# A graph layer with 16 experts: residual rows rebuilt at the output projection, gate-bias products behind the expert loop, paced expert loads

## What was changed

The base is no longer made early and stored: when the neighbour sums are done, x (again from its input) and the stored xn are loaded in five groups, GpSimd adds them, and VectorE adds the biases and then the projected tile. The ten products of the gates with b2 and their additions come after the expert loop; only the gate transposes stay ahead of it. ScalarE starts two expert loads instead of eight; nine (3 to 8 and 12 to 14) are started by GpSimd, two at first and one more each time that one has landed.

```diff
-            sp.wait_ge(base_ready, NT)
-            sp.dma_start(base_rows.rearrange("(t p) d -> p t d", p=P), xr[:, :, :]).then_inc(base_stored, 16)
...
-            sp.wait_ge(rst_ready, NT)
-            sp.dma_start(xr[:, :, :], base_rows.rearrange("(t p) d -> p t d", p=P)).then_inc(base_in, 16)
+            sp.wait_ge(neigh_ps, NT)
+            xn_v = xn_rows.rearrange("(t p) d -> p t d", p=P)
+            for i in range(LN_GROUPS):
+                if i == LN_GROUPS - 1:
+                    sp.wait_ge(xpad_ready, 2)
+                    sp.dma_start(xr[0:LAST, NT - 1, :], x[(NT - 1) * P:N, :]).then_inc(base_in[i], 16)
+                tiles_of_x(i, base_in[i])
+                sp.dma_start(xn[:, 2 * i:2 * i + 2, :], xn_v[:, 2 * i:2 * i + 2, :]).then_inc(base_in[i], 16)
...
-            for e in (12, 13, 14):
-                expert(e)
...
-            for t in range(NT):
-                pool.wait_ge(xn_ready, t + 1)
-                link(pool.tensor_tensor(xr[:, t, :], xr[:, t, :], xn[:, t, :], ALU.add))
-                link(pool.tensor_tensor(xr[:, t, :], xr[:, t, :], bias_b2[:, :], ALU.add))
-                pool.sem_inc(base_ready, 1)
+            pool.sem_inc(bias_ready, 1)
...
+            pool.wait_ge(rst_ready, NT)
+            link(pool.memset(xr[96:P, NT - 1, :], 0.0))
+            pool.sem_inc(xpad_ready, 1)
+            for t in range(NT):
+                r = rows(t)
+                pool.wait_ge(base_in[t // 2], 48 if t // 2 == LN_GROUPS - 1 else 32)
+                pool.tensor_tensor(xr[0:r, t, :], xr[0:r, t, :], xn[0:r, t, :], ALU.add).then_inc(base_ready, 1)
...
+            pool.wait_ge(xg_in[1], 16)
+            pool.wait_ge(mix_ps, NT)
+            late = [3, 4, 5, 6, 7, 8, 12, 13, 14]
+
+            def load_next():
+                e = late.pop(0)
+                pool.dma_start(arena[:, expert_at(e):expert_at(e) + EW], ew[e]).then_inc(ew_in[e], 16)
+
+            load_next()
+            load_next()
             for e in range(EXP):
                 pool.wait_ge(ew_in[e], 16)
                 pool.sem_inc(w_ready, 1)
+                if e >= 3 and late:
+                    load_next()
...
-                    if g == HIGH_FROM:
-                        act.wait_ge(base_stored, 16)
-                        act.wait_ge(xn_stored, 16)
                     t = g - HIGH_FROM
+                    act.wait_ge(xn_ready, t + 1)
...
-            for e in range(1, 9):
+            for e in range(1, 3):
                 act.dma_start(arena[:, expert_at(e):expert_at(e) + EW], ew[e]).then_inc(ew_in[e], 16)
...
+                    dve.wait_ge(xn_stored, 16)
+                    dve.wait_ge(xnt_ps, t + 1)
                     dve.wait_ge(xn_hi_ready, t + 1)
...
-                dve.wait_ge(base_in, 16)
+                dve.wait_ge(base_ready, t + 1)
+                if t == 0:
+                    dve.wait_ge(bias_ready, 1)
+                link(dve.tensor_tensor(xr[0:r, t, :], xr[0:r, t, :], bias_b2[0:r, :], ALU.add))
                 dve.wait_ge(out_ps, t + 1)
...
-            for t in range(NT):
-                r = rows(t)
-                dve.wait_ge(gb_ps, t + 1)
-                dve.tensor_tensor(xr[0:r, t, :], xr[0:r, t, :], bank[2 + t % 2][0:r, :], ALU.add).then_inc(gb_added, 1)
...
             for t in range(NT):
                 r = rows(t)
+                dve.wait_ge(gb_ps, t + 1)
+                link(dve.tensor_tensor(xr[0:r, t, :], xr[0:r, t, :], bank[2 + t % 2][0:r, :], ALU.add))
+                dve.sem_inc(gb_added, 1)
                 dve.wait_ge(yg_in[t], 32)
...
-                for t in tiles:
-                    r = rows(t)
-                    pe.wait_ge(gt_saved, t + 1)
-                    if t >= 2:
-                        pe.wait_ge(gb_added, t - 1)
-                    pe.matmul(bank[2 + t % 2][0:r, :], gates_t[:, t * P:t * P + r], b2_sb[:, :],
-                              start=True, stop=True).then_inc(gb_ps, 1)
...
+            for f in range(len(FC_TILES) - 1):
+                turn_gates(f)
             pe.wait_ge(x2_ready, NT)
             for a in range(2):
                 pe.wait_ge(xg_in[a], 16)
                 turn_rows(a)
+            turn_gates(len(FC_TILES) - 1)
+            pe.wait_ge(gt_saved, NT)
...
+            pe.wait_ge(b2_in, 16)
+            for t in range(NT):
+                r = rows(t)
+                if t >= 2:
+                    pe.wait_ge(gb_added, t - 1)
+                pe.matmul(bank[2 + t % 2][0:r, :], gates_t[:, t * P:t * P + r], b2_sb[:, :],
+                          start=True, stop=True).then_inc(gb_ps, 1)
```

More of the change, by code:

```diff
@@ L77, in layer @@
     xn_rows = nc.dram_tensor("xn_rows", [NT * P, D], f32, kind="Internal").ap()
-    base_rows = nc.dram_tensor("base_rows", [NT * P, D], f32, kind="Internal").ap()
     xs = nc.dram_tensor("slots", [XS_ROWS, D], f32, kind="Internal").ap()
@@ L253, in layer @@
             sem(s) for s in ("xpad_ready", "zeros_ready", "pool_chain", "consts_ready"))
-        base_ready = sem("base_ready")
+        base_ready, bias_ready = sem("base_ready"), sem("bias_ready")
         dve_chain, var_ready, std_ready, xn_ready = (sem(s) for s in ("dve_chain", "var_ready", "std_ready", "xn_ready"))
@@ L262, in layer @@
         spare_ready, spare_used, spare_in = sem("spare_ready"), sem("spare_used"), sem("spare_in")
-        xn_stored, base_stored, base_in, xn_hi_ready, xn_lo_ready = (
-            sem(n) for n in ("xn_stored", "base_stored", "base_in", "xn_hi_ready", "xn_lo_ready"))
+        xn_stored, xn_hi_ready, xn_lo_ready = (sem(n) for n in ("xn_stored", "xn_hi_ready", "xn_lo_ready"))
+        base_in = [sem(f"base_in{i}") for i in range(LN_GROUPS)]
         spare_chain, spare_waited = sem("spare_chain"), sem("spare_waited")
@@ L355, in _, with tiles_of_x @@
             xv = x[0:(NT - 1) * P, :].rearrange("(t p) d -> p t d", p=P)
-            def tiles_of_x(i):
+            def tiles_of_x(i, landed):
                 sp.dma_start(xr[:, 2 * i:min(2 * i + 2, NT - 1), :],
-                             xv[:, 2 * i:min(2 * i + 2, NT - 1), :]).then_inc(x_in[i], 16)
+                             xv[:, 2 * i:min(2 * i + 2, NT - 1), :]).then_inc(landed, 16)
             def columns_of_w(i, landed):
                 sp.dma_start(w_qkv[:, (i + 1) % 3, :, :], wqkv[:, :, i * D:(i + 1) * D]).then_inc(landed, 16)
-            tiles_of_x(0)
-            tiles_of_x(1)
-            tiles_of_x(2)
+            tiles_of_x(0, x_in[0])
+            tiles_of_x(1, x_in[1])
+            tiles_of_x(2, x_in[2])
             columns_of_w(1, wk_in)
-            tiles_of_x(3)
+            tiles_of_x(3, x_in[3])
             columns_of_w(0, wq_in)
-            tiles_of_x(4)
+            tiles_of_x(4, x_in[4])
             sp.wait_ge(xpad_ready, 1)
@@ L711, in _ @@
             act.wait_ge(mix_ps, NT)
-            for e in range(1, 9):
+            for e in range(1, 3):
                 act.dma_start(arena[:, expert_at(e):expert_at(e) + EW], ew[e]).then_inc(ew_in[e], 16)
             exponents(len(FC_TILES) - 1)
-            for t in range(NT):
-                act.wait_ge(gt_ps, t + 1)
-                act.activation(gates_t[:, t * P:(t + 1) * P], bank[t % 2][0:EXP, 0:P], copy).then_inc(gt_saved, 1)
+            for tiles in FC_TILES[:-1]:
+                for t in tiles:
+                    act.wait_ge(gt_ps, t + 1)
+                    act.activation(gates_t[:, t * P:(t + 1) * P], bank[t % 2][0:EXP, 0:P], copy).then_inc(gt_saved, 1)
             for a in range(2):
@@ L723, in _ @@
                                copy).then_inc(xgt_saved[a], 1)
+            for t in FC_TILES[-1]:
+                act.wait_ge(gt_ps, t + 1)
+                act.activation(gates_t[:, t * P:(t + 1) * P], bank[t % 2][0:EXP, 0:P], copy).then_inc(gt_saved, 1)
             act.wait_ge(eb1_in, 16)
@@ L1322, in _ @@
             ranks(len(FC_TILES) - 1)
-            pe.wait_ge(b2_in, 16)
-            for f, tiles in enumerate(FC_TILES):
-                pe.wait_ge(gates_ready, f + 1)
-                for t in tiles:
-                    if t >= 2:
-                        pe.wait_ge(gt_saved, t - 1)
-                    pe.transpose(bank[t % 2][0:EXP, 0:P], gates[:, t, :], ident[:, :]).then_inc(gt_ps, 1)
-                for t in tiles:
-                    r = rows(t)
-                    pe.wait_ge(gt_saved, t + 1)
-                    if t >= 2:
-                        pe.wait_ge(gb_added, t - 1)
-                    pe.matmul(bank[2 + t % 2][0:r, :], gates_t[:, t * P:t * P + r], b2_sb[:, :],
-                              start=True, stop=True).then_inc(gb_ps, 1)
             def turn_rows(a):
@@ L1343, in turn_rows, with turn_gates @@
                 ins.then_inc(xgt_ps[a], 1)
+            def turn_gates(f):
+                pe.wait_ge(gates_ready, f + 1)
+                for t in FC_TILES[f]:
+                    if t >= 2:
+                        pe.wait_ge(gt_saved, t - 1)
```

(3 more changed lines are left out.)

## The computation

```python
xn = layernorm(x)
neigh = segment_sum(xn[src], dst, 1250)
gnn = relu(((1 + eps) * xn + neigh) @ W1 + b1) @ W2 + b2 + xn
mix = (relu(q k^T * scale) v per head) @ W_out.T + b_out     # q, k, v from xn
x = x + gnn + mix
xt = layernorm(x)
probs = softmax(xt @ router_w.T + router_b)
gates = top-2 of probs, zero elsewhere
x = x + sum over e of gates[:, e] * (gelu(xt @ w1[e].T + b1[e]) @ w2[e].T + b2[e])
```

## The kernel as it stood

| what | value |
|---|---|
| median of 3 runs | 813.71 us |
| the profiled execution: its own time, its span | 813.19 us, 811.4 us |
| busy: TensorE (PE), VectorE (DVE), ScalarE (ACT), GpSimd (POOL) | 722.5, 441.4, 221.3, 133.8 us |
| chain that ended last, share of the span | PE 81%, DVE 9%, POOL 3%, DMA 3% |
| expert loads `arena<-in_ew`, 1 MB: SyncE x8, ScalarE x8, median to landing | 11.3 us, 14.3 us |
| gather of a slot tile `arena<-slots`, 256 KB, x32, median to landing | 2.7 us |
| GpSimd's additions to the base, L492 and L493, x10 each, mean | 1.287 us, 1.332 us |
| GpSimd's own direct DMA starts, busy on the engine | 0.5 to 0.8 us each |
| one tile of the output projection on TensorE (80 matmuls in 34.53 us, eight a tile) | 3.45 us |

### Profiler output for the unedited kernel

How to read it: one execution, slowest core, us unless ns; L and a number is a source line. 1 busy time by engine, 2 the same in 40 slices (tenths; PEclk the granted TensorE clock), 3 DMA queues, 4 the chain that set the end, 5 groups by cost and what they waited for, 6 DMA issues and landing times.

```text
span 811.4 us, 11860 instructions
## 1 busy us (share of the span) xinstructions
PE 722.5 (89%) x3591; PEld 438.2 (54%) x3592; DVE 441.4 (54%) x1350; ACT 221.3 (27%) x456; POOL 133.8 (16%) x191
## 2 busy tenths in 40 slices
PE   4878889999999999999999999999995899999900
PEld 2444444455555555555555457778882367667600
DVE  5945665358788787697742233343556333332324
ACT  2212211133232232232332033233341033434400
POOL 8945334000000000000000000020212000000054
PEclk9899999999999999999999999999997589999955
DMA  9530000060634706173376500010238564343367
GB/s 293 164 130 0 1 0 2 0 241 35 259 113 161 266 10 260 74 253 135 140 271 228 213 0 1 1 64 15 79 133 321 239 250 137 105 138 121 116 186 233
DMA packets 48769, 109.34 MB, mean 135 GB/s; under 512 B 6700, under 2 KB 6716, under 8 KB 46272
## 3 DMA queue, kind: packets, MB, share of 16 engines
q1 hardware_dynamic: 43936, 89.03, 30.5%
q0 software_dynamic: 3616, 11.17, 4.4%
q10 hardware_dynamic: 1152, 8.39, 2.6%
HBM read 44.79 MB, written 63.78 MB: 134 GB/s over the span
## 4 chain that ended last, share of the span: by engine, by line
PE 81%; DVE 9%; POOL 3%; issue 3%; DMA 3%; ACT 1%; SPq 0%; POOLq 0%; DVEq 0%
PE bank L1208 11%; PE bank L1191 10%; PE bank L1299 8%; PE bank L1245 7%; PE bank L1360 7%; PE bank L1090 7%; PE bank L1127 6%; PE bank L1373 6%; PE bank L1159 5%; PE bank L1170 4%; PE bank L1230 4%; POOL arena L598 2%; PE bank L1336 2%; DMA arena<-in_x 2%; PE bank L1342 2%
## 5 line engine op out<-in xcount | busy, mean ns | idle before, releaser
L843 DVE TENSOR_SCALAR arena<-iota,arena 125x128 f16<-125x128 f16 x392 | 113.2, 289 | 43.8 <-PE bank L1090 32.5
L845 DVE TENSOR_SCALAR arena<-iota,arena 125x320 f16<-125x320 f16 x392 | 120.3, 307 | 0.0
L674 ACT ACTIVATE arena<-bank 128x416 f32<-128x416 f32 (+1 forms) x120 | 62.2, 518 | 155.1 <-PE bank L1191 152.1
L873 DVE TENSOR_SCALAR arena<-bank 128x416 f32<-128x416 f32 (+1 forms) x120 | 69.0, 591 | 61.8 <-PE bank L1191 61.6
L1208 PE MATMUL bank<-arena 128*64 128x416 f32 (+1 forms) x480 | 97.2, 525 | 0.4 <-DVE arena L873 0.4
L1159 PE MATMUL bank<-arena 128*128 128x416 f32 (+1 forms) x192 | 81.8, 579 | 3.2 <-DMA arena<-in_wqkv 1.9
L1090 PE MATMUL bank<-arena 125*128 125x320 f16 x392 | 72.1, 302 | 8.6 <-DVE arena L845 8.4
L1299 PE MATMUL bank<-arena 128*128 128x384 f32 (+2 forms) x256 | 70.3, 430 | 0.0
L1360 PEld LDWEIGHTS bank<-arena 128*128 128x128 f32 x448 | 52.8, 197 | 17.1 <-issue 15.7
L1360 PE MATMUL bank<-arena 128*128 128x128 f32 x448 | 55.1, 283 | 6.3 <-issue 5.3
L1159 PEld LDWEIGHTS bank<-arena 128*128 128x128 f32 x192 | 40.3, 217 | 35.5 <-issue 33.0
(11 more groups left out here) (210 smaller groups left out, 1033.3 us busy)
## 6 DMA issues: line engine op xcount, KB each, us to landing
slots<-arena SPq DMA_DIRECT2D x6, 5376.0 KB, 17.1
slots<-arena SPq DMA_DIRECT2D x2, 5120.0 KB, 16.6
arena<-in_ew SPq DMA_DIRECT2D x8, 1024.0 KB, 11.3
arena<-in_ew ACTq DMA_DIRECT2D x8, 1024.0 KB, 14.3
arena<-slots SPq DMA_DIRECT2D x32, 256.0 KB, 2.7
slots<-arena SPq DMA_DIRECT2D x28, 256.0 KB, 2.0
arena<-in_gw SPq DMA_DIRECT2D x2, 2048.0 KB, 10.2
arena<-in_wqkv SPq DMA_DIRECT2D x3, 1024.0 KB, 15.7
```

Source lines behind the costliest of these rows:

```text
L674: act.activation(probs[0:kt, s % NPB, 0, 0:n], bank[2 * (s % 2)][0:kt, 0:n], ACT.Relu).then_inc(p0_ready, 1)
L843: dve.tensor_scalar(ring[:, at_slot:at_slot + P], iota16[0:CE, 0:P], window_cols[:, i % WBUF, 1, k:k + 1], None, ALU.is_equal)
L845: dve.tensor_scalar(ring[:, at_slot + P:at_slot + OHW], iota16[0:CE, :], window_cols[:, i % WBUF, 0, k:k + 1], None, ALU.is_equal).then_in ...
L873: dve.tensor_single_scalar(probs[0:kt, s % NPB, 1, 0:n], bank[2 * (s % 2) + 1][0:kt, 0:n], 0.0, op=ALU.max).then_inc(p1_ready, 1)
```

## Timing with the edit

Faster: a run takes 2.7% less time than it did.

The changed kernel takes 791.7 us (median of 4 runs, 788.58 to 796.31) against 813.43 us before (4 runs, 812.87 to 814.99). The ratio is 0.973 (95% interval 0.971 to 0.976): faster by 21.7 us, where 9 us were forecast and 798 us was the lower bound.

A forecast was written before the change was run, and what follows sets the result against it. The loop's start was taken to be set by the last scatter, gather, transposes, load starts and weight copy. Terms -13 (earlier start), +3 (half clock) and +0.8 (tail) gave about -9 us: 804.5 us, range 798 to 811 us.

The forecast's parts named there:

- GpSimd's twenty early additions: Ahead of the output projection: the removed additions were not what TensorE waited for, so nothing was counted.
- The turn into the loop: From routing to the expert loop: moving ten products behind it starts the loop 13 us earlier, 3 us given back.
- The start was put at 638: The loop's first product was to start at 638 instead of 650.93, 13 us earlier.
- The terms that the forecast priced: Before the loop: scatter issue 626.05 + 1.33, landing 3 us, gather 2.7, two load starts about 0.6 each, weight copy 0.71.
- The 3 us for more rounds at half clock: First loop rounds: TensorE does less before the loop, so they should run longer at half clock; 3 us given back.
- The 3 us and 2.7 us: At the turn into the loop: 3 us for the last scatter to land, then 2.7 us for a tile's gather to land.
- The tail: After the loop: one more VectorE addition per tile, hidden by gathers except the last tile's, 0.75 us; summed as 0.8.
- The output projection: VectorE idled 2.74 us per tile, so its second addition fits; GpSimd's 1.3 us additions stay under the 3.43 us pace.
- The way to a slower kernel: In the loop: two paced loads in flight land too slowly, stalling some 15 us, to about 820 us; slower 0.08.

## Review

### Why the forecast had the direction but not the size

**The main cause.** The kernel got faster by 21.7 us where 9 were forecast, and the larger part came from a stretch for which nothing was counted. The step that failed: the forecast said that GpSimd's twenty early additions were not what TensorE waited for, and put their removal at nothing. TensorE did wait for them, at one remove; without them the kernel is 12 to 14 us faster. While GpSimd adds two SBUF tensors, VectorE's scalar-operand instructions take longer: an 80 x 500 int32 one took 1.48 us beside the additions and 0.41 without, an 80 x 40 fp32 one 1.29 and 0.25. VectorE prepares the normalised rows and the edge tables there, and in the kernel before it was busy 19.79 of the 20 us from 20 on, with 22 instructions; after the change it was busy 11.62 us with 40. TensorE waited for it, 4.29 us ahead of the first edge transpose alone. The row before the change, then the one after:

```profile
46.38 0.27 PE L1071 MATMUL bank<-ident,arena 80*80 80x80 f32 x1 [4.29 <-DVE arena L802]
...
36.54 0.23 PE L1090 MATMUL bank<-ident,arena 80*80 80x80 f32 x1
```

With the additions alone put back into the changed kernel it took 805.51 instead of 791.7 us, and its output projection started at 439.42, as in the kernel before (439.70). With the early store and the wait for it put back instead, on the same chip, it took 793.28 us. So the additions are the cause, worth 12.2 to 13.8 us, and not the store or its wait. Nor is it the reload ahead of the output projection: with the new reload kept and the additions back, the output projection starts as late as before.

The forecast gave no row for its nothing. GpSimd itself had time to spare: it waited 11.0 us for TensorE right after the additions. What showed the cost was VectorE, full from 20 to 40 us, and the durations of its instructions beside and without the additions.

The Trainium skill, page "SBUF — State Buffer", section "Who interferes with whom", says that GpSimd and VectorE share a pair of SBUF ports, which one instruction holds until it ends; that `copy`, `cast` and `tensor_scalar` can take the pair, and that `tensor_reduce` never contends on trn2. No run here shows the ports themselves, but the durations agree: the scalar forms stretch to 1.26 to 1.52 us, about one addition (mean 1.29 to 1.33 us) with its gap, and the reduction takes 0.66 us either way.

**Clock.** Part of these 12 to 14 us is TensorE at half clock. From 20 to 120 us its mean granted clock was 0.90 before the change, 0.91 with the additions put back, and 0.98 in the profiled execution after. How often it falls varies: with the store put back it was 0.95, and the output projection started at 429.29 instead of 425.24. This goes with the changed kernel's spread of 788.58 to 796.31 us. What makes the clock fall in one run and not in another stays open.

**The turn into the loop**, from the end of routing to the loop's first product, was forecast 13 us earlier by moving the gate-bias products behind the loop, with 3 us given back for slower first rounds: 10 us in all. Measured from the output projection's start, the loop's first product came 9.96 us earlier. That the two agree is luck: three steps were off, and two of them nearly cancelled:
- The start was put at 638; counted from the output projection's start as it was before, it came at 626.51 + 14.46 = 641.0. The terms that the forecast priced reach only 635.0, so some 3 us were left for the transposes, which took 1.1. Not counted were 4.01 us of TensorE's five register loads ahead of the loop and 2.2 us in which SyncE, after the scatter has landed, reads the gather's addresses. With four more loads on TensorE's queue the gap was 6.61 us, so one costs 0.65 us. In the kernel before they ran while TensorE still worked on the products: only 1.02 us of idle time, a wait for VectorE, lay between the transposes and the first product. The two load starts by GpSimd and the weight copy, which the forecast did add, ran beside the transposes and the register loads. The Trainium skill, page "DMA: Bandwidth & Descriptors", section "Latency and other measured facts", gives about 600 ns as the floor of a `tensor_load`. The trace shows less: the records of these loads on TensorE's queue take 0.30 to 0.32 us, and only with the register instructions behind each does one cost 0.65 us.
- The 3 us for more rounds at half clock did not come. The first group took 5.62 us against 5.55, and from the loop's start to the end it took 159.89 us against 160.47.
- The gain was credited to the moved products alone. With the products put back ahead of the loop and the loads still paced, the stretch from the output projection's start to the loop took 211.36 us, all of the old 211.23. But with the products moved and the loads not paced it took 208.63, because the last scatter, now with five 1 MB loads in flight, then lands after 8.91 us instead of 3.33 and the gather after 4.94 instead of 2.92. Only the two together give the measured 201.27. The 3 us and 2.7 us that the forecast allowed for scatter and gather came near only because the loads are paced.

**The tail**, with the ten additions moved into it, was forecast 0.8 us longer. VectorE still waits 0.34 us for the last gather after the moved additions, so they cost nothing.

**The output projection** came out as said, with room for VectorE's second addition and GpSimd's: 34.53 us for its 80 matmuls before and after, and VectorE still waits 1.27 to 2.14 us for TensorE in each tile after the first.

**The way to a slower kernel**, that paced loads land too late and the loop stalls by some 15 us, did not happen: a paced 1 MB load landed in 7.0 us (median), and from its second round the loop repeats every 8.5 us. A small stall can come from the gathers beside these loads: with the products ahead of the loop again the first round took 11.88 us instead of 10.55, behind a gather of 7.26 us.

### What to carry to other kernels

When one of GpSimd and VectorE looks cheap because it is off the critical path, compare the duration of the other's instructions with what the same forms take when the first is idle; a slice where an engine is 99% busy with few instructions is such a sign. When two things fill one wait (here small products on TensorE and the loads that delay a scatter), taking away one shows only the other: undo each by itself before crediting either. Work that a queue did behind a busy engine, such as register loads, comes into sight when that engine runs empty.

### What the runs showed of the hardware that was not expected

- VectorE's scalar-operand instructions beside GpSimd's two-tensor additions took 1.48 instead of 0.41 us (80 x 500 int32) and up to 1.29 instead of 0.25 us (80 x 40 f32); a reduction was unchanged at 0.66 us.
- A register load on TensorE's queue, with the register instructions behind it, cost 0.65 us when nothing hid it; the load alone is recorded with 0.30 to 0.32 us.
- The scatter of the last 98 rows, started while five loads of 1 MB were in flight, landed after 8.91 us; with no load in flight, after 3.33 us.
